# A scatter of weighted rows with accumulate replaced by plain stores into five fixed-capacity tables, read back through ScalarE's queue

### Which function is being tuned?

```python
h = jnp.maximum(_layernorm(x), 0.0)                       # after layer 0
alpha = jnp.concatenate([h[row], h[col]], axis=-1) @ weight   # row = src, col = dst
alpha = edge_weight1 * alpha
sums = segment_sum(alpha, row)
counts = segment_sum(ones, row)
x = x + sums / jnp.maximum(counts, 1.0)[:, None] + bias
```

### Which lines change?

Layer 1 is rewritten. Each weighted row gets a slot of its own in one of five DRAM tables `slots` (one for each of five stretches of groups: 40, 60, 50, 28, 18), in which every source block has a fixed number of places (4, 6, 5, 3, 2 times 128). The row has 131 numbers (the features, a one, the weight, the low part of the source), and the indirect DMA that writes it no longer accumulates or waits for an earlier one. VectorE works out each edge's place (`rank_bin`, three operations for each table and block; two tables during layer 0, three during layer 1), from counts that ScalarE makes in layer 0 (`sum_spans`). The tables are first filled with blank rows (`blank`). While a later stretch is scattered, the blocks of an earlier one are read back (`rows_back`, on ScalarE's queue, 495 loads), VectorE makes masks by the low part (`own_masks`), TensorE sums the rows of each source (`block_sum`), and VectorE adds them to `sums` in SBUF (`add_block`). The last table is read after the scatter. The last stage reads `sums`, not the four tables.

```diff
-NACC = 4
-RW = D + 2
+RW = D + 3
+RS = D + 2
+SCAT = (40, 60, 50, 28, 18)
+CAPS = (4, 6, 5, 3, 2)
+NR = len(SCAT)
+SA = tuple(sum(SCAT[:r]) for r in range(NR + 1))
+NSG = sum(SCAT)
+RING1 = 4
+UNIT = 4
+SEGMENTS = ((0, 0, 17, 0, 0, 0), (0, 0, 3, 0, 0, 17),
+            (1, 0, 25, 4, 0, 0), (1, 0, 5, 0, 100, 25),
+            (2, 1, 20, 4, 0, 0), (2, 1, 5, 4, 80, 20),
+            (3, 2, 14, 7, 0, 0), (4, 3, 9, 11, 0, 0), (5, 4, 14, 7, 0, 0))
+LAST_SCATTER = 7
+RANK_IN = {0: ((1, 6),), 1: ((2, 4),), 2: ((3, 5),), 3: (), 4: (), 5: ()}
+BLANK_IN = {0: ((1, 32),), 1: ((2, 20), (3, 12), (4, 8)), 2: (), 3: (), 4: ()}
...
-    acc = [dram(f"acc{k}", (AW, RW), F32) for k in range(NACC)]
+    slots = [dram(f"slots{r}", (TRASH + (T - PADT + 2) * P, RW), F32) for r in range(NR)]
...
+        def rank_bin(dve, r, n, semaphore, at):
+            lo, hi = SA[r] * GT, (SA[r] + SCAT[r]) * GT
+            dve.tensor_scalar(member[:, 0:hi - lo], bins[:, lo:hi], iota[:, bass.ds(n, 1)], None,
+                              ALU.is_equal).then_inc(semaphore, 1)
+            hold(dve, semaphore, at + 1)
+            dve.tensor_tensor_scan(running[:, 0:hi - lo], member[:, 0:hi - lo], member[:, 0:hi - lo],
+                                   first_at[:, r, bass.ds(n, 1)], ALU.add, ALU.max).then_inc(semaphore, 1)
+            hold(dve, semaphore, at + 2)
+            dve.copy_predicated(place_f[:, lo:hi], member[:, 0:hi - lo], running[:, 0:hi - lo]
+                                ).then_inc(semaphore, 1)
+            hold(dve, semaphore, at + 3)
...
+        def blank(eng, r, i, each, semaphore):
+            eng.dma_start(slots[r][bass.ds(i * (each * P), each * P), :].rearrange(
+                "(p u a) c -> p u (a c)", p=P, a=UNIT),
+                zero_rows[:, :].unsqueeze(1).broadcast_to([P, each // UNIT, UNIT * RW])).then_inc(semaphore, 16)
...
+                def sum_spans(c, s):
+                    for n in range(sum(COUNT_AT[:s]), sum(COUNT_AT[:s + 1])):
+                        at = c * sum(COUNT_AT) + n
+                        for r in range(NR):
+                            lo, hi = SA[r] * GT, (SA[r] + SCAT[r]) * GT
+                            done = act.activation(place_f[:, lo:hi], bins[:, lo:hi], ACT.Abs,
+                                                  bias=minus_bin[:, bass.ds(at, 1)],
+                                                  accum_out=spans[:, r, bass.ds(at, 1)])
+                        done.then_inc(s_hist, 1)
+                        hold(act, s_hist, at + 1)
+                with act.Fori(0, COUNT_CHUNKS) as c:
+                    blank(act, 0, c, BLANK_L0, s_zero)
+                    spreads(c, lambda s: sum_spans(c, s))
...
+                def group_in(turn, first, i):
+                    n = turn * (NSG // 2) + first // 2 + i
+                    q = first % 2
+                    at = first + i * 2
+                    base = sp.value_load(base_now[0:1, bass.ds(at, 1)], min_val=0, max_val=NP)
+                    hold(sp, s_valp[1], n * 2 + (q + 1))
+                    sp.dma_start(drow[q][:], dst16_flat[bass.ds(at * (GT * P), GT * P)].partition_broadcast(P)
+                                 ).then_inc(s_drow[q], 16)
+                    sp.dma_start(win[q][:], h2_table[bass.ds(base, W), :]).then_inc(s_win1[q], 16)
+                def body(turn, k):
+                    hold(sp, s_turned, turn + 1)
+                    hold(sp, s_start, 2 * turn + 1)
+                    group_in(turn, 0, 0)
+                    for seg, (p, r, its, per, first_bin, first_it) in enumerate(SEGMENTS):
+                        def step(i, last=False):
+                            for q in range(2):
+                                if p < NR and not (last and q):
+                                    group_in(turn, SA[p] + 2 * first_it + q + 1, i)
...
+                def group_masks(turn, first, i):
+                    n = turn * (NSG // 2) + first // 2 + i
+                    q = first % 2
+                    g = n * 2 + q
+                    at = first + i * 2
+                    hold(dve, s_drow[q], n * 16 + 16)
+                    hold(dve, s_valp[1], g + 1)
+                    dve.tensor_scalar(pick[:, q, :], drow[q][:], part_now[:, bass.ds(at, 1)], None,
+                                      ALU.is_equal).then_inc(s_pick, 1)
+                    for h in range(2):
+                        hold(dve, s_scat[q][h], (first // 2 + i) * (16 * HG) + 16)
+                    cols = bass.ds(at * GT, GT)
+                    dve.scalar_tensor_tensor(slot_f[q][:], key[:, cols], turn_col[:], place_f[:, cols], ALU.is_equal,
+                                             ALU.mult).then_inc(s_slot, 1)
+                    dve.tensor_copy(val[:, q * GT:(q + 1) * GT, D + 1:RW], w_lo[:, cols, :])
+                    hold(dve, s_slot, g + 1)
+                    dve.tensor_scalar(idx[q][:], slot_f[q][:], trash_f[:], None, ALU.add).then_inc(s_idx, 1)
+                def own_masks(turn, seg, i, n):
+                    r = SEGMENTS[seg][1]
+                    b = ring(SEGMENTS[seg][3], n)
+                    hold(dve, s_back[b], uses(turn, seg, i, n) * 16 + 16)
+                    hold(dve, s_red, job(turn, seg, i, n) + (RING1 + 1 - before(seg, n)))
+                    dve.tensor_tensor(own[b][:, 0:CAPS[r], :], tags[:, :].unsqueeze(1).broadcast_to([P, CAPS[r], P]),
+                                      back[b][:, 0:CAPS[r], RW - 1].unsqueeze(2).broadcast_to([P, CAPS[r], P]),
+                                      ALU.is_equal).then_inc(s_mask, 1)
+                def add_block(turn, seg, i, n):
+                    _, r, _, per, first_bin, _ = SEGMENTS[seg]
+                    b = ring(SEGMENTS[seg][3], n)
+                    hold(dve, s_red, job(turn, seg, i, n) + (RING1 + 1))
+                    here = sums[:, bass.ds(first_bin + i * per + n, 1), :].rearrange("p a c -> p (a c)")
+                    dve.tensor_tensor(here, here, ps_red[b][:, 0:RS], ALU.add).then_inc(s_reda, 1)
...
+                        def step(i, last=False):
+                            for q in range(2):
+                                if p < NR and not (last and q):
+                                    group_masks(turn, SA[p] + 2 * first_it + q + 1, i)
+                                for e, (r1, many) in enumerate(ranks):
+                                    for m in halves(many)[q]:
+                                        rank_bin(dve, r1, i * many + m, s_rank,
+                                                 turn * RANKED + ranked + i * (3 * per_it) + 3 * (
+                                                     sum(x for _, x in ranks[:e]) + m) + RANKED1)
+                                for n in halves(per)[q]:
+                                    own_masks(turn, seg, i, n)
+                                    if n > 1:
+                                        add_block(turn, seg, i, n - 2)
+                            for n in range(max(per - 2, 0), per):
+                                add_block(turn, seg, i, n)
...
+                def gather(turn, first, i):
+                    n = turn * (NSG // 2) + first // 2 + i
+                    q = first % 2
+                    g = n * 2 + q
+                    hold(pe, s_pick, g + 1)
+                    hold(pe, s_win1[q], n * 16 + 16)
+                    for h in range(2):
+                        hold(pe, s_valc[h], g + 1)
+                        for j in range(HG):
+                            tile = h * HG + j
+                            mm = pe.matmul(ps_val[q][h][:, j, :], pick[:, q, tile * P:(tile + 1) * P], win[q][:],
+                                           start=True, stop=True)
+                        mm.then_inc(s_valp[h], 1)
+                def block_sum(turn, seg, i, n):
+                    r = SEGMENTS[seg][1]
+                    b = ring(SEGMENTS[seg][3], n)
+                    hold(pe, s_mask, job(turn, seg, i, n) + 1)
+                    hold(pe, s_reda, job(turn, seg, i, n) + (RING1 + 1 - before(seg, n)))
+                    for a in range(CAPS[r]):
+                        mm = pe.matmul(ps_red[b][:, 0:RS], own[b][:, a, :], back[b][:, a, 0:RS],
+                                       start=(a == 0), stop=(a == CAPS[r] - 1))
+                    mm.then_inc(s_red, 1)
+                def body(turn, k):
+                    for seg, (p, r, its, per, first_bin, first_it) in enumerate(SEGMENTS):
+                        with pe.Fori(0, its) as i:
+                            for q in range(2):
+                                if p < NR:
+                                    gather(turn, SA[p] + 2 * first_it + q, i)
+                                for n in halves(per)[q]:
+                                    block_sum(turn, seg, i, n)
...
+                def copies(turn, first, i):
+                    n = turn * (NSG // 2) + first // 2 + i
+                    q = first % 2
+                    for h in range(2):
```

(150 more changed lines are left out.)

373 lines of the change are left out of this document (208 added, 165 removed).

### What does the profiler show before the change?

One profiled execution on the slowest core, in us unless ns is written; L12 is line 12 of the kernel. 1 busy time (PEld: TensorE's weight loads), 2 busy tenths in 40 slices (PEclk: granted clock), 3 DMA queues, 4 the chain that ended last, 5 costly groups with the idle time before them and its releaser, 6 DMA issues. The chain is left out here.

```text
span 5502.3 us, 99690 instructions
## 1 busy us (share of the span) xinstructions
PE 3191.3 (58%) x23190; PEld 3069.3 (56%) x23190; DVE 2517.8 (46%) x12615; ACT 1715.2 (31%) x4286; POOL 4043.2 (73%) x3169
## 2 busy tenths in 40 slices
PE   2456656555655543246666666666666666666636
PEld 2456655555555543246666666666666666666635
DVE  4798866666666630553333333333333333333336
ACT  1127755555555555421111111111111111111101
POOL 0457777777777777448888888888888888888880
PEclk8778877777777866566666666666666666666658
DMA  4445544444333422334445544544445445544449
GB/s 136 107 124 138 156 123 122 119 118 122 118 119 116 121 72 64 81 71 58 57 57 59 58 57 58 59 58 57 57 58 59 57 57 58 58 57 57 59 73 245
DMA packets 533537, 481.90 MB, mean 88 GB/s; under 512 B 68981, under 2 KB 428401, under 8 KB 533132
## 3 DMA queue, kind: packets, MB, share of 16 engines
q0 software_dynamic: 276544, 207.59, 29.0%
q1 hardware_dynamic: 238298, 237.44, 15.9%
q10 hardware_dynamic: 18338, 32.83, 1.7%
HBM read 325.28 MB, written 154.72 MB: 87 GB/s over the span
## 5 line engine op out<-in xcount | busy, mean ns | idle before, releaser
L1425 POOL DMA_INDIRECT acc<-val,idx x1568 | 2438.6, 1555 | 489.8 <-issue 401.0
L745 POOL DMA_INDIRECT gath<-h_table,stage x1568 | 1515.6, 967 | 513.1 <-issue 476.9
L1365 PE MATMUL ps_sum<-r,equal 128*128 x3136 | 696.8, 354 | 1061.4 <-DVE place L1329 1061.4
L1365 PEld LDWEIGHTS ps_sum<-r,equal 128*128 128x128 f32 x3136 | 680.7, 329 | 1097.8 <-issue 1097.8
L1080 PE MATMUL ps_w<-spread,gath 128*128 128x128 f32 x3136 | 613.7, 376 | 584.5 <-DMA gath<-h_table,stage 358.4
L1080 PEld LDWEIGHTS ps_w<-spread,gath 128*128 128x128 f32 x3136 | 572.9, 282 | 608.5 <-issue 607.3
L1396 ACT ACTIVATE mix<-ps_mix 128x512 f32<-128x512 f32 x392 | 234.1, 597 | 2062.8 <-PE ps_mix L1372 2062.8
L1372 PE MATMUL ps_mix<-equal,place 128*128 128x128 f32 x3136 | 726.6, 425 | 0.0
L1372 PEld LDWEIGHTS ps_mix<-equal,place 128*128 128x128 f32 x3136 | 685.9, 330 | 0.0
L1066 PE MATMUL ps_pick<-tab,onehot 128*128 128x98 bf16 x9408 | 556.1, 225 | 153.6 <-DVE picked L785 116.1
L1019 ACT ACTIVATE spread<-spread,alpha,neg_alpha 128x128 f32<-128x128 f32 x1568 | 624.3, 480 | 24.4
(11 more groups left out here) (232 smaller groups left out, 2175.3 us busy)
## 6 DMA issues: line engine op xcount, KB each, us to landing
lo_rows<-lo_src_flat SPq DMA_DIRECT2D x196, 256.0 KB
lo_rows<-lo_dst_flat SPq DMA_DIRECT2D x196, 256.0 KB
srow<-src_flat SPq DMA_DIRECT2D x196, 256.0 KB, 3.5
acc<-zero_tile ACTq DMA_DIRECT2D x104, 247.5 KB
part_acc<-acc SPq DMA_DIRECT2D x56, 455.0 KB, 6.0
gath<-h_table,stage POOLq DMA_INDIRECT x1568
acc<-val,idx POOLq DMA_INDIRECT x1568, 3.3
h_table<-h_out SPq DMA_DIRECT2D x28, 448.0 KB, 3.1
```

The source lines that it names most:

```text
L745: pool.indirect_dma_start(gath[:, s, j, :], None, h_table, bass.IndirectOffsetOnAxis(ap=stage[s][:, j:j + 1], axis=0)).then_inc(s_gath[s], 16)
L1365: mm = pe.matmul(ps_sum[q][:, j, :], equal[:, q * GT + j, :], r4[:, bass.ds((i * 2 + q) * GT + j, 1), :].rearrange("p a c -> p (a c)"), st ...
L1425: pool.indirect_dma_start(acc[j % NACC], bass.IndirectOffsetOnAxis(ap=idx[q][:, j:j + 1], axis=0), val[:, q * GT + j, :], None, compute_op ...
```

### How fast was the old version?

| | |
|---|---|
| median of 3 runs | 5515.2 us (5514.31 to 5517.66) |
| span of the profiled execution | 5502.3 us |
| GpSimd busy | 4043.2 us (73%) |
| TensorE busy | 3191.3 us (58%) |
| VectorE busy | 2517.8 us (46%) |
| ScalarE busy | 1715.2 us (31%) |
| start of the last stage (first load of its weights) | 5334.0 us into the span |

### Faster or slower?

New time over old: 1.0124, so slower.

The changed kernel takes 5581.6 us (median of 4 runs, 5575.07 to 5588.79) beside 5514.8 before (also of 4): the ratio is 1.0124 with a 95% interval of 1.0109 to 1.0138. The change costs 67 us, 1.2%. The profiled executions have spans of 5587.0 and 5502.3 us, 84.7 us apart; the small table splits that difference. Its bounds are read from GpSimd's timeline: first operation behind the gathers of layer 0, first and last scatter of layer 1, and the first load of the last stage's weights.

A forecast was written before the change was run, and what follows sets the result against it. Not GpSimd but a loop through TensorE's order would bound layer 1: 2940 us, as before; layer 0 adds 60, set-up 50, the last stage gains 60 to 80: 5570 us, 8 in 10 between 4950 and 5850.

The forecast's parts named there:

- The bound leaves GpSimd: Layer 1's scatters: GpSimd alone would allow 10.2 us a group, 2000 us for 196; the forecast expected another bound.
- terms that add up to 11.8 to 17.3, not 18: Layer 1, groups with reads: copies, issue, landing, masks and products, gather and semaphores, summed as 12 to 18 us, about 14.5.
- What closes the loop: Layer 1, 156 groups: ScalarE's copies, reads, landing, masks, TensorE's sums, then the next gather and copies; about 14.5 us a group.
- The surcharge of 100 us for reads behind the blank writes: Layer 1, second stretch: blank writes stand ahead of the reads in the same queue, some 100 us more.
- The blocks read after the scatter: End of layer 1: the last table's 98 blocks, read with the scatter over, about 160 us.
- the sum of layer 1: Layer 1: 40 groups at 10.4, 156 at 14.5, 100, and about 160 make 2940 us, as much as before.
- The last stage: Last stage: without the 56 loads of 455 KB from the old tables it gains 60 to 80 us.
- the set-up: Before layer 1's scatters: set-up of layer 1 costs 50 us.
- Layer 0: Layer 0: GpSimd-bound, but VectorE gets some 3 us a group of ranking, costing 60 us.
- The other side: Layer 1: reads land fast, masks and products overlap copies, loop below GpSimd's 10.2 us, program near 4850 us; faster 0.43.

### Why was the prediction right?

The forecast was 5570 us, slower than before by 1%, and 5581.6 was measured, so the direction, the size and the range held. In the profiled executions the 1568 scatters won 177 us and the last stage 52; layer 0 lost 165, the blocks read after the scatter 133, the set-up 16. The steps, one by one:

**The bound leaves GpSimd: right, and the main cause.** The forecast priced a scatter without accumulate from the gather of layer 0, 10.2 us a group of eight against 14.9, and said that GpSimd would not stay the bound, since TensorE sums the blocks read beside a group before it gathers the next group. Measured: 10.3 us a group (where no blank writes run beside it) with the reads and sums left out, but 14.3 to 15.6 us in the 156 groups that have reads beside them (forecast 14.5, the middle of terms that add up to 11.8 to 17.3, not 18; mean 14.8). With nothing changed but TensorE's order, the next gather ahead of the sums, these groups fell to 11.1 (12.0 in the last 18) and the program from 5581.6 to 5043.1 us, 8.6% less than the kernel before. That order is why the change won 177 us in the scatter where some 720 were to be had.

**What closes the loop: half of it named.** The forecast had one path into the masks: ScalarE's copies, then its reads, then their landing. The trace has a second: VectorE waits for a scatter to land, writes indices, ranks blocks, and only then makes the masks. In the groups with reads beside them VectorE waited 529 us in all for reads and 343 us for scatters. With the reads moved to SyncE's queue, which opens only the first path, the program took 5476.0 us, 106 less, and the groups beside which VectorE still ranks stayed at 14.4 and 14.9 us. So the queue named in the change is not the main cause; where the sums stand in TensorE's order is.

**The surcharge of 100 us for reads behind the blank writes: open.** The 60 groups with both are the fastest of the 156, 14.25 us, but each of their sums has four matmuls where the next 50 groups have six. And in them every other step from group to group takes 15.5 us and the rest 13.0, 2.5 us apart, where the groups without blank writes have 0.3 to 0.8. No run left the blank writes of these groups out and kept their reads.

**The blocks read after the scatter, and the sum of layer 1:** 160 us forecast, 138 measured from the last scatter to the last stage; layer 1 as a whole 2940 forecast, 2878 measured (2740 and 138). The last stage won 52 us where 60 to 80 were forecast, and the set-up cost 16 in place of 50.

**Layer 0: mis-sized, with one engine left out.** The forecast gave it 60 us, for VectorE's ranking. It lost 165. Some 95 of them had come by the last gather, and ScalarE's counts, which the forecast left out, are the cause of most: while ScalarE makes the 500 counting instructions, it is busy 554 of 630 us where it was busy 424, and 14 groups of gathers take 158.6 us in place of 142.6; with the counts made twice they took 218.5. The other 70 are a backlog of sums that is worked off after the last gather, and whose length stayed the same with the counts made twice. Whether VectorE's ranking keeps it up, so that the 60 us forecast for it were about right, was not isolated.

That the forecast came within 12 us of the median all the same is luck: 105 us too little for layer 0 and about 18 for the last stage stand against about 60 too much for layer 1 and 34 too much for the set-up.

**The other side** was 4850 us, if the loop fell below GpSimd's pace. It did not, but one change of order brought it near, to 5043.

### What carries over to other kernels?

When a pipeline gets a second stream of work, write down each engine's order of issue and look for a loop through them: an engine that serves both streams must take the work that the bottleneck waits for first, and the work that has slack behind it. All engines below 60% busy with a steady period was the sign of such a loop here; moving the reads to another queue won 106 us, the change of order 539. Price helper work on the engine that does it in the stage where it runs, even where that stage has another bottleneck: ScalarE was already busy 424 of 630 us where the counts were put.

### What did the runs show of the hardware that was not expected?

An indirect DMA of 128 rows costs GpSimd 1.55 us with accumulate and 0.97 us in most cases without (1.04 on average), with 0.30 us between two; the row grew from 130 to 131 numbers meanwhile.

A gather whose operands had been ready for 13.5 us (mask done at 4333.44, start at 4346.96) did not start while TensorE stood idle for 8.4 of them with sums in front of it. The Trainium skill says under "PSUM — Partial Sum Buffer", section "Engine vs sequencer instructions", that matmuls start and complete in program order; this trace agrees, and this order in TensorE's program cost the kernel 539 us.

Transfers under way delay the landing of a scatter. With the reads on SyncE's queue, and three blank writes and two pairs of reads under way, the scatter that VectorE waited for was released at 3319.02, 7 us after its last DMA left GpSimd (3310.96 and 0.97 us); in the changed kernel's third stretch, which has no blank writes, the wait at 4347.14 ended 1.6 us after the last DMA of its group (4344.61 and 0.97 us). Blank writes alone do it: with no block read back at all, every other group of the second stretch, which has the blank writes, landed 6.6 us after its last DMA (median, by the trace's semaphore events), and the groups of the last three stretches, which have none, 1.3 to 2.7 us.
